# Queries and keys projected transposed in the second phase of a three-phase kernel

### What is the reference?

```python
def _layer(x, wqkv, qs, ksc, wo, lg, lb, w1, b1, w2, b2):
    h = shift_token(x)
    q, k, v = jnp.split(h @ wqkv, 3, axis=-1)
    q, k, v = (to_heads(q), to_heads(k), to_heads(v))
    q = l2norm(q) * qs
    k = l2norm(k) * ksc
    q, k = rotary_xpos(q, k)          # q*cos*scale + rotate_half(q)*sin*scale, k with 1/scale
    o = local_attention(q, k, v)      # softmax(8 q k^T, masked to 128 keys back) v
    x = x + o @ wo
    h = shift_token(x)
    h = (h - mu) / jnp.sqrt(var + 1e-05) * lg + lb
    h = h @ w1 + b1
    a, g = jnp.split(h, 2, axis=-1)
    return x + (a * jax.nn.gelu(g, approximate=False)) @ w2 + b2
```

### What does the change do?

In the second phase the weights of queries and keys become the stationary operand and the activations of both tiles the moving one, so that heads stand on the partitions and rows in the columns; the transposes of queries and keys and ScalarE's copies of them go. The weights' columns are ordered so that each head's two halves of 32 lie in two tiles: scores are then products over 32 partitions, two for each head. The sum of squares over a head runs through a 32x32 block transpose on VectorE (dve.transpose), a sum, and a second block transpose that spreads the inverse norm. GpSimd adds the halves, and writes the finished queries and keys straight into qT and kT. The rotation tables are no longer multiplied by the scales on GpSimd: the scales are per-partition scalars of VectorE's products. ScalarE scales the probabilities of the last four heads, which GpSimd did. The bias term of both gated layers is computed in the first phase on VectorE, by multiplying and summing against the transposed weights, and the 88 matmuls of one column go. The first phase loads the first rows ahead of its constants. ORDER_A and ORDER_B are new on all engines.

```diff
+            def shift(t, _):
+
+                if t not in SHIFT_PARTS:
+                    return
+                layer, part = SHIFT_PARTS[t]
+                dve.wait_ge(shift_in, 32)
+                dve.wait_ge(turned_in, 16 * layer + 16)
+                for n in part:
+                    dve.tensor_tensor_reduce(out=w1_turned[:, n, :], in0=w1_turned[:, n, :], in1=shift_b[:, layer, :], scale=1.0, scalar=0.0,
+                                             op0=ALU.mult, op1=ALU.add, accum_out=raw["b1"][:, layer, n:n + 1]).then_inc(shift_done, 1)
+                if t == max(SHIFT_PARTS):
+                    dve.wait_ge(shift_done, B_LAYERS * B_IN)
+                    dve.tensor_tensor(raw["b1"][:], raw["b1"][:], b1_next[:], ALU.add).then_inc(shift_added, 1)
+                    dve.wait_ge(shift_added, 1)
...
-            ring.wait_drained(pe, PAIRS - 1, ("y", 0))
-            pe.wait_ge(raw_in, 160)
-            for n in range(B_IN):
-                for c in range(KC):
-                    ins = pe.matmul(ring.out(PAIRS - 1, ("y", 0), B_IN)[:, n:n + 1], raw["w1"][:, c, n * P:(n + 1) * P],
-                                    raw["gb"][:, 1, c:c + 1], start=(c == 0), stop=(c == KC - 1))
-            ins.then_inc(next_bias, 1)
...
-        rope_in = sb("rope_in", [P, 2, 2, 2, B_HD])
-        rope = sb("rope", [P, 2, 2, 2, B_HD])
+        rope = [sb(f"rope{k}", [P, 2, 2, 2 * P]) for k in range(2)]
-        hT_hi = [sb(f"hT_hi{b}", [P, KC, P], F32R) for b in both]
-        hT_lo = [sb(f"hT_lo{b}", [P, KC, P], F32R) for b in both]
-        qk_cos = [sb(f"qk_cos{b}", [P, 2, B_HEADS, B_HD]) for b in both]
-        qk_sin = [sb(f"qk_sin{b}", [P, 2, B_HEADS, B_HD]) for b in both]
-        squares = [sb(f"squares{b}", [P, 2 * B_HEADS]) for b in both]
-        r_norm = [sb(f"r_norm{b}", [P, 2 * B_HEADS]) for b in both]
-        qT = [sb(f"qT{b}", [P, pairs, P]) for b in both]
-        kT = [sb(f"kT{b}", [P, pairs, 2 * P]) for b in both]
+        hT_hi = sb("hT_hi", [P, KC, 2 * P], F32R)
+        hT_lo = sb("hT_lo", [P, KC, 2 * P], F32R)
+        qk_cos = [[sb(f"{of}_cos{m}", [P, 2, 2 * P]) for m in both] for of in "qk"]
+        qk_sin = [[sb(f"{of}_sin{m}", [P, 2, 2 * P]) for m in both] for of in "qk"]
+        blocks = sb("blocks", [P, 2 * P])
+        squares = [[sb(f"{of}_squares{m}", [P, B_HEADS]) for m in both] for of in "qk"]
+        r_norm = [[sb(f"{of}_r_norm{m}", [P, B_HEADS]) for m in both] for of in "qk"]
+        qT = sb("qT", [P, 2, 2, 2 * P])
+        kT = sb("kT", [P, 2, 2, B_KEYS])
...
+            def kmove(t, _):
...
+                ring.wait_full(sp, t, ("s3", 0))
+                sp.dma_start(kT[:, :, :, 0:P], kT[:, :, :, 2 * P:]).then_inc(k_moved, 16)
...
+            def halves(t, m, n):
+
+                pool.wait_ge(sq_ready[n][m], t + 1)
+                pool.tensor_tensor(qk_cos[n][m][:, 0, :], qk_sin[n][m][:, 0, :], qk_sin[n][m][:, 1, :], ALU.add).then_inc(half_ready[n][m], 1)
+
+            def invert_norm(t, m, n):
+
+                pool.wait_ge(squares_ready[n][m], t + 1)
+                pool.tensor_tensor(r_norm[n][m][:], squares[n][m][:], power[:, 0:B_HEADS], ALU.pow).then_inc(r_ready[n][m], 1)
+
+            def rotate(t, m, n):
+
+                ring.wait_drained(pool, t, ("qk"[n], m))
+                pool.tensor_tensor(qk_cos[n][m][:], qk_cos[n][m][:], qk_sin[n][m][:], ALU.add).then_inc(rotated[n][m], 1)
+
+            def finish(t, m, n):
+
+                pool.wait_ge(spread_ready[n][m], t + 1)
+                if t > 0:
+                    ring.wait_full(pool, t - 1, ("s3", 1))
+                    if n == 1:
+                        pool.wait_ge(k_moved, 16 * t)
+                to = kT[:, m, :, P:] if n else qT[:, m, :, :]
+                pool.tensor_tensor(to, qk_cos[n][m][:], qk_sin[n][m][:, 0:1, :].broadcast_to([P, 2, 2 * P]), ALU.mult)\
+                    .then_inc(qk_ready[n][m], 1)
...
+            def scale(t, b):
+
+                pool.wait_ge(r_sum_ready[b], 2 * t + 1)
+                for m in (0, 1):
                     p = probs[b][:, m, :, :, :]
                     r = r_sum[b][:, None, 2 * m:2 * m + 2, None].broadcast_to([P, B_BLOCKS, 2, B_HALF])
+                    pool.tensor_tensor(p, p, r, ALU.mult).then_inc(p_scaled[0][b], 1)
...
-            def turn_qk(t, b):
-
-                if t == 0:
-                    act.wait_ge(consts_ready, 7)
-                    act.wait_ge(weights_in, 64)
-                ring.wait_full(act, t, ("kT", b))
-
-                for job in ("s2", "s3"):
-                    ring.wait_last_full(act, t, (job, b))
-                act.wait_ge(k_moved[1 - b], 16 * t)
-                ring.read(t, act.activation(kT[b][:, :, P:2 * P], ring.out(t, ("kT", b), 512).rearrange("p (i q) -> p i q", i=pairs),
-                                          ACT.Copy), ("kT", b))
-                ring.wait_full(act, t, ("qT", b))
-                ring.read(t, act.activation(qT[b][:], ring.out(t, ("qT", b), 512).rearrange("p (i q) -> p i q", i=pairs),
-                                          ACT.Copy), ("qT", b))
...
+            def scale2(t, b):
+
+                act.wait_ge(r_sum_ready[b], 2 * t + 2)
+                for n in range(4, 8):
+                    p = probs[b][:, n // 2, :, n % 2, :]
+                    ins = act.activation(p, p, ACT.Copy, scale=r_sum[b][:, n:n + 1])
+                    if n % 2:
+                        ins.then_inc(p_scaled[1][b], 1)
...
-            def sums(t, b, n):
-
-                part = slice(n * B_HEADS, n * B_HEADS + B_HEADS)
-                dve.wait_ge(sq_ready[n][b], t + 1)
-                summed[t, b, n] = own.mark(dve.tensor_reduce(squares[b][:, part], qk_sin[b][:, n, :, :], AX.X, ALU.add))
-
-            def spin(t, b, n, job):
-
-                dve.wait_ge(rope_ready, t + 1)
-                x = ring.out(t, (job, b), B_INNER).rearrange("p (h d) -> p h d", d=B_HD)
-                halves = ring.out(t, (job, b), B_INNER).rearrange("p (h a d) -> p h a d", a=2, d=B_HD // 2)
-                sin_out = qk_sin[b][:, n, :, :].rearrange("p h (a d) -> p h a d", a=2)
-                cos = rope[:, b, 0:1, n, :].broadcast_to([P, B_HEADS, B_HD])
-                dve.tensor_tensor(qk_cos[b][:, n, :, :], x, cos, ALU.mult)
-                part = slice(n * B_HEADS, n * B_HEADS + B_HEADS)
-                own.after(summed[t, b, n])
-                dve.tensor_scalar(squares[b][:, part], squares[b][:, part], 1e-24, None, ALU.max)\
-                   .then_inc(squares_ready[n][b], 1)
-                for a in range(2):
-                    sin = rope[:, b, 1:2, n, a * 32:a * 32 + 32].broadcast_to([P, B_HEADS, 32])
-                    ins = dve.tensor_tensor(sin_out[:, :, a, :], halves[:, :, 1 - a, :], sin, ALU.mult)
-                ring.read(t, ins, (job, b))
...
+            def spin(t, m, n, job):
+
+                layer = t // PAIRS
+                if t == 0:
+                    dve.wait_ge(minus_ready, 1)
+                dve.wait_ge(half_ready[n][m], t + 1)
+                turned = own.mark(dve.transpose(blocks[:], qk_cos[n][m][:, 0, :]))
+                dve.wait_ge(rope_loaded[t % 2], 16 * (t // 2) + 16)
+                x = ring.out(t, (job, m), 512).rearrange("p (a q) -> p a q", a=2)
+                cos, sin = (rope[t % 2][:, n, a, :] for a in range(2))
+                scale = [qk_scale[:, layer, n, a:a + 1] for a in range(2)]
+                minus = qk_minus[:, layer, n:n + 1]
+
+                def scaled(to, a, by, table):
+                    return dve.scalar_tensor_tensor(out=to, in0=x[:, a, :], scalar=by, in1=table, op0=ALU.mult, op1=ALU.mult)
+
+                scaled(qk_cos[n][m][:, 1, :], 1, scale[1], cos)
+                own.after(turned)
+                summed = own.mark(dve.tensor_reduce(squares[n][m][:], blocks[:].rearrange("p (j d) -> p j d", d=B_QUAD), AX.X, ALU.add))
+                scaled(qk_cos[n][m][:, 0, :], 0, scale[0], cos)
+                own.after(summed)
+                dve.tensor_scalar(squares[n][m][:], squares[n][m][:], 1e-24, None, ALU.max).then_inc(squares_ready[n][m], 1)
+                scaled(qk_sin[n][m][:, 0, :], 1, minus, sin)
+                ring.read(t, scaled(qk_sin[n][m][:, 1, :], 0, scale[0], sin), (job, m))
+
+            def spread(t, m, n):
+
+                dve.wait_ge(r_ready[n][m], t + 1)
+                dve.wait_ge(rotated[n][m], t + 1)
+                dve.transpose(qk_sin[n][m][:, 0, :].rearrange("p (j d) -> p j d", d=B_QUAD),
+                              r_norm[n][m][:, :, None].broadcast_to([P, B_HEADS, B_QUAD])).then_inc(spread_ready[n][m], 1)
...
-            def bias(t, _):
-
-                if t == 0:
-                    pe.wait_ge(weights_in, 64)
-                    pe.wait_ge(early_in, 16)
-                    ring.wait_bank(pe, t, ("bias", 0))
-                    for n in range(n_in):
-                        for c in range(KC):
```

(105 more changed lines are left out.)

405 lines of the change are left out of this document (180 added, 225 removed).

### What did one profiled run look like?

One profiled execution on the slowest core, in us unless ns is written; L12 is line 12 of the kernel. 1 busy time (PEld: TensorE's weight loads), 2 busy tenths in 40 slices (PEclk: granted clock), 3 DMA queues, 4 the chain that ended last, 5 costly groups with the idle time before them and its releaser, 6 DMA issues. The chain is left out here.

```text
span 1060.9 us, 27790 instructions; the slowest of 8 cores (1053.2 to 1060.9 us)
## 1 busy us (share of the span) xinstructions
PE 963.7 (91%) x9750; PEld 869.6 (82%) x9750; DVE 752.4 (71%) x2617; ACT 708.6 (67%) x2018; POOL 643.6 (61%) x623
## 2 busy tenths in 40 slices
PE   4789999998888999999999999899999999668997
PEld 3678888898876788989888988889899999567886
DVE  2597888876356887787688768767876765379664
ACT  2668888887236687778777868787687753265530
POOL 1455656554166987776798678577866731446442
PEclk9689999999879999999999999999999999889999
DMA  6004332211141222232243323431222132522100
GB/s 154 23 23 78 109 103 70 71 42 32 40 120 56 82 80 68 61 87 84 72 120 86 106 83 89 131 89 53 81 81 81 36 93 84 171 81 79 51 1 20
DMA packets 92429, 81.43 MB, mean 77 GB/s; under 512 B 10306, under 2 KB 85124, under 8 KB 91524
## 3 DMA queue, kind: packets, MB, share of 16 engines
q1 hardware_dynamic: 82404, 73.15, 24.0%
q10 hardware_dynamic: 9504, 5.44, 2.0%
q0 software_dynamic: 384, 1.05, 0.3%
HBM read 52.66 MB, written 14.42 MB: 63 GB/s over the span
## 5 line engine op out<-in xcount | busy, mean ns | idle before, releaser
L1395 POOL TENSOR_TENSOR b_sb_probs<-b_sb_probs,b_sb_r_sum 128x384 f32<-128x384 f32 x128 | 107.4, 865 | 100.1 <-DVE b_sb_r_sum L1675 99.9
L1502 ACT ACTIVATE b_sb_probs<-b_sb_probs,b_sb_neg_top 128x192 f32<-128x192 f32 x256 | 113.1, 443 | 6.0 <-DVE b_sb_neg_top L1644 5.6
L589 ACT ACTIVATE a_probs<-a_probs,a_neg_top 128x128 f32<-128x128 f32 x256 | 99.0, 395 | 5.5 <-DVE a_neg_top L735 5.4
L61 PE MATMUL psum<-b_sb_fT_lo,b_sb_w_hi 128*128 128x256 f32 x352 | 101.2, 288 | 0.0
L63 PE MATMUL psum<-b_sb_fT_hi,b_sb_w_hi 128*128 128x256 f32 x352 | 98.4, 280 | 0.0
L62 PE MATMUL psum<-b_sb_fT_hi,b_sb_w_lo 128*128 128x256 f32 x352 | 98.3, 279 | 0.0
L496 POOL TENSOR_TENSOR a_probs<-a_probs,a_r_sum 128x512 f32<-128x512 f32 x64 | 65.3, 1042 | 52.6 <-DVE a_r_sum L759 50.1
L61 PE MATMUL psum<-b_sb_w_lo,b_sb_hT_hi 128*128 128x512 f32 x192 | 84.2, 438 | 5.0 <-DVE b_sb_qk_sin L1626 4.1
L62 PE MATMUL psum<-b_sb_w_hi,b_sb_hT_lo 128*128 128x512 f32 x192 | 76.8, 400 | 0.5 <-issue 0.5
L63 PE MATMUL psum<-b_sb_w_hi,b_sb_hT_hi 128*128 128x512 f32 x192 | 77.1, 402 | 0.0
L1644 DVE CUSTOM_DVE_ANT_0 b_sb_probs<-psum,b_sb_mask 128x192 f32<-128x192 f32 x256 | 73.4, 351 | 4.5 <-PE psum L1865 4.5
(11 more groups left out here) (325 smaller groups left out, 3651.3 us busy)
## 6 DMA issues: line engine op xcount, KB each, us to landing
Y<-b_sb_y SPq DMA_DIRECT2D x64, 128.0 KB, 2.1
b_sb_kT<-b_sb_kT SPq DMA_DIRECT2D x31, 256.0 KB, 3.5
b_sb_rope_in<-b_rope SPq DMA_DIRECT2D x16, 256.0 KB, 3.4
b_sb_res<-Y SPq DMA_DIRECT2D x32, 128.0 KB, 2.8
b_sb_v_far<-b_sb_v_own SPq DMA_DIRECT2D x64, 64.0 KB, 2.1
b_sb_x_f<-Y SPq DMA_DIRECT2D x64, 64.0 KB, 2.1
b_sb_res_f<-Y SPq DMA_DIRECT2D x32, 128.0 KB, 3.1
b_sb_h_in<-Y ACTq DMA_DIRECT2D x60, 64.0 KB, 2.1
```

What stands on the lines that cost most here:

```text
L61: pe.matmul(out, w_hi, x_lo, start=first, stop=False)
L589: ins = act.activation(probs[b][:, h, :], probs[b][:, h, :], ACT.Exp, bias=neg_top[b][:, h:h + 1], scale=-1.0, accum_out=row_sum[b][:, h:h ...
L1395: pool.tensor_tensor(p, p, r, ALU.mult)\
L1502: ins = act.activation(probs[b][:, n // 2, :, n % 2, :], probs[b][:, n // 2, :, n % 2, :], ACT.Exp, bias=neg_top[b][:, n:n + 1], scale=-1. ...
```

### How long did it take before?

| | us |
|---|---|
| Time, median of three runs | 1069.7 |
| Profiled execution, span of the slowest core | 1060.9 |
| TensorE (PE) busy | 963.7 (91%) |
| TensorE weight loads (PEld) busy | 869.6 (82%) |
| VectorE (DVE) busy | 752.4 (71%) |
| ScalarE (ACT) busy | 708.6 (67%) |
| GpSimd (POOL) busy | 643.6 (61%) |

### What was predicted before the run?

The prediction took TensorE to bound the second phase in steady state. From 1069.7 us it took 33 (transposes) + 14 (bias matmuls) - 8 (waits) - 1 (reductions) = 38 us, giving about 1032 us, range 1010 to 1058.

### Faster or slower?

New time over old: 1.0274, so slower.

The changed kernel takes 1104.6 us (median of 4 runs, 1090.9 to 1111.4), the kernel before beside it 1070.1 us (4 runs, 1064.4 to 1073.2). The ratio is 1.0274, with a 95% interval of 1.0207 to 1.0342. I had forecast 1032 us: the direction was wrong.

A forecast was written before the change was run, and what follows sets the result against it.

The forecast's parts named there:

- What was predicted of VectorE: Second phase: query and key work adds some 3 us a step, 27 to 30 of 33 us; waits return 8 us.
- The block transposes: VectorE's query and key work, second phase: two block transposes per tile and matrix, estimated at 0.35 us each.
- The transposes of queries and keys: TensorE, second phase: two groups of eight removed per step, 1.03 us each; 33 us off over sixteen steps.
- The scores: TensorE, second phase: 32 calls instead of 16 per tile on four 32-row groups, group's 1.53 us taken as unchanged.
- The projections in columns of 256: TensorE, second phase: pairs of 256 columns instead of single 512 keep the column count and cost nothing.
- The strongest way to a slower kernel: Second phase: 32-row scores don't overlap (+48 us), VectorE stalls TensorE: 1088 us; chance of slower by over 1%: 0.05.
- The bias matmuls: Head of second phase: 8.3 us plus 3.2 us of wait and a lower clock afterwards; removal saves 12 us.
- their tail in the first phase: The 44 bias matmuls ending the first phase take 6.7 us beside normalisation and stores; removal saves 2 us.
- the reductions in the first phase: The 22 bias reductions add about 8 us to VectorE in the first phase, of which 1 us is charged.

### Why was the prediction wrong?

**The main cause** is VectorE's job on a projected matrix of queries or keys. It grew from about 2.45 to 3.6 us, four times a step, and it holds a PSUM bank that TensorE needs for later groups: 8.18 us from the first matmul to the last product, where it had been 5.84. With the same change but that job cut to 2.06 us (no block transposes, one product less; "the short job" below) the kernel took 1064.5 us, level with the kernel before (ratio 1.000, 0.9965 to 1.0035), where the full change took 1.0274 times as long; the second phase took 599.2 us instead of 626.0.

**A second cause** is the start of the second phase. With only the first phase changed, which takes the bias matmuls away but leaves the old form of queries and keys, the second phase took 599.5 us; with the full change it took 26.5 us more. Of these the stretch up to the first scores has 17.0 (15.1 to 32.1), the next three steps 11.8, the twelve after them 4.6, and 6.4 come back at the end (each a median of the cores, so they add up only nearly). The short job takes 23 us from those twelve steps and only 5 from the start. So the long job ate the gain that the steps should have had, and the start added a loss of its own.

**What was predicted of VectorE:** its 3 us more a step would lift it from 27 to 30 us of a 33 us step, and 8 us in all would be lost to waits. This is the step that failed, in two ways. The size was too low: the jobs grew by 4.6 us a step (14.4 against 9.8), and VectorE as a whole from 155.55 to 182.15 us in 200. The block transposes took 0.43 us each, not 0.35, and the clamp, left out of the sum, grew from 0.27 to 0.46. And the price was set by the average load, as if there were slack up to a full engine. There was none for these jobs: in the kernel before, at 78% load, 47.5 us of extra products put into them made the second phase 49.2 us longer, with VectorE then at 81%. Taking VectorE work out elsewhere did nothing: with the low parts of the gated product cut to 16 columns, VectorE's load was as low as without the block transposes (171.93 and 171.21 us of 200), yet the second phase took 629.9 us against 610.6. The short job gave back 26.8 us (626.0 against 599.2). It is 0.4 us shorter than the job before the change, so the growth from 2.45 to 3.6 us alone cost less: in proportion about 20 us, an estimate from these figures, where 8 had been forecast. In the changed kernel the jobs' time is not passed on in full: 1.54 us less in each of 64 jobs, about 99 us of VectorE in all, gave those 26.8.

**Why a job's length should matter so much** is argued, not shown: TensorE takes the eight banks in turn and works in a fixed order, so one bank held longer stops all groups behind it. The bank's hold goes from 8.18 to 8.04 and 6.95 us as first the block transposes and then a product are left out, and a step between the third and the seventh from 34.94 to 34.99 and 33.45 us, which fits. Two things don't. With copies of the probabilities moved from VectorE to ScalarE the hold was 7.70 us and a step 35.60. And in steps 7 to 15 the block transposes cost 10 us, though the hold there goes only from 8.01 to 7.81 us without them. So the hold alone does not set the step, and what passes the job's length on stays open.

**The transposes of queries and keys** were put at 2 x 1.03 us a step, 33 us in all. That read the durations of two records. From the start of each group to that of the next they took 1.58 us a step, 25 us in all. The step fell by only 0.6 us (35.54 to 34.94) with the change. With the short job it fell by 2.1 us, to 33.45.

**The scores** on four groups of 32 rows were assumed to cost what they did on two of 64, and did: 2.96 against 2.92 us a step. The projections in columns of 256 were assumed to cost nothing. Their matmuls do start 0.12 us apart, but all projections of a step took 9.56 us instead of 9.00, and 8.69 with the short job: so most of the excess is waiting and not columns. The strongest way to a slower kernel was named as scores that don't overlap, with stalls by VectorE besides; the first half is refuted, the second is what happened.

**The bias matmuls** at the head were put at 12 us, their tail in the first phase at 2, and the reductions in the first phase at a cost of 1. Measured with the first phase alone changed: the head 9.3 us shorter, of which 6.1 were left at the end of the second phase, the first phase 6.6 us longer, no change of the total (1075.9 us, ratio 1.0005). The forecast was 13 us net. Whether the 22 reductions (7.9 us of VectorE) or the new order make the first phase longer is open.

**The start of the second phase was not in the sum at all.** Before, the first scores of a tile need the queries and keys of that tile; now all four matrices, of both tiles, must be projected, rotated, normalised and scaled first. The head is the time from the first transposes of the phase to its first scores. With the bias matmuls gone from it in both cases, the old one took 15.1 us and the new one 32.1, 17 us more, and 30.9 even with the short job. First scores of the two kernels on core 0, the one with only the first phase changed and then the full change:

```profile
315.60 2.84 PE L1882 MATMUL psum<-b_sb_kT,b_sb_qT 64*64 64x192 f32 x32 [0.69 <-ACT b_sb_qT L1530]
```

```profile
297.60 0.69 PE L1838 MATMUL psum<-c_ident,b_sb_h_in 128*128 128x128 f32 x2 [11.13 <-DMA c_ident<-ident]
298.08 4.90 PE L71 MATMUL psum<-b_raw_w 128*128 128x128 f32 x22
302.77 0.64 PE L1838 MATMUL psum<-c_ident,b_sb_h_in 128*128 128x128 f32 x2
...
330.04 2.87 PE L1897 MATMUL psum<-b_sb_kT,b_sb_qT 32*64 32x192 f32 x64 [16.13 <-POOL b_sb_qT L1405]
```

GpSimd in the same stretch, the first and the last operation of its unbroken work ahead of those scores:

```profile
309.76 1.65 POOL L1390 TENSOR_TENSOR b_sb_k_r_norm<-b_sb_k_squares,b_sb_power 128x8 f32<-128x8 f32 x1 [0.43 <-DVE b_sb_k_squares L1659]
...
328.69 1.25 POOL L1405 TENSOR_TENSOR b_sb_qT<-b_sb_q_cos,b_sb_q_sin 128x512 f32<-128x512 f32 x1
```

TensorE stands idle for 16.13 us ahead of the first scores, while GpSimd works without a gap from 309.76 to 329.94 us on the norms, sums and products of all four matrices. One of them is long in itself, the last power: 3.16 us instead of 1.65, beside a subtraction of VectorE that splits weights.

```profile
321.51 2.04 DVE L1799 TENSOR_TENSOR b_sb_w_lo<-b_raw_w,b_sb_w_hi 128x1536 fp32r<-128x1536 f32 x1
```

```profile
321.89 3.16 POOL L1390 TENSOR_TENSOR b_sb_q_r_norm<-b_sb_q_squares,b_sb_power 128x8 f32<-128x8 f32 x1
```

TensorE, idle since its last transposes ended at 313.9 us, was granted 0.50, the 1.2 GHz level, from 320 to 332 us, and the first tile's scores take 2.87 us where the second's take 1.56. With only the first phase changed the first scores took 2.84 us, at 0.50 too (315 to 319 us), so the level is no part of the difference. Of the 17 us, moving the 22 filler matmuls (298.08 us, they compute nothing that is used) ahead of both tiles' transposes gave 2.3 back, and a product in place of GpSimd's power 2.9; the rest was not taken apart. This head is why the short job only reaches level: its steps 3 to 15 take 408.9 us instead of the 428.2 before the change, and its head and first steps give 16.0 of those 19.3 us back (126.4 against 110.4), with the first phase's 6 us on top; 4.5 us come back after the last scores, where less work is left.

### What carries over to other kernels?

When work moves from a busy engine to one with slack, ask which buffer the new work holds and who takes that buffer next: here, in the kernel before, slack of 22% in the average was worth nothing for jobs that hold PSUM banks of an engine that works in a fixed order. Read what a group costs from its start to the start of the next, not from its record. And put the chain ahead of the first step into the sum as a term of its own: batching two tiles into one operand makes the first result wait for both.

### What did the runs show of the hardware?

A small operation of VectorE on SBUF can wait for the end of a GpSimd operation. Timeline of VectorE and then GpSimd, core 0 after:

```profile
508.69 0.16 DVE L1659 TENSOR_SCALAR b_sb_k_squares<-b_sb_k_squares 128x8 f32<-128x8 f32 x1
...
511.04 0.82 DVE L1659 TENSOR_SCALAR b_sb_q_squares<-b_sb_q_squares 128x8 f32<-128x8 f32 x1
```

```profile
508.92 1.65 POOL L1390 TENSOR_TENSOR b_sb_k_r_norm<-b_sb_k_squares,b_sb_power 128x8 f32<-128x8 f32 x1 [0.28 <-DVE b_sb_k_squares L1659]
510.54 1.29 POOL L1395 TENSOR_TENSOR b_sb_k_cos<-b_sb_k_cos,b_sb_k_sin 128x512 f32<-128x512 f32 x1
```

The same clamp of 8 columns takes 0.16 us with GpSimd idle, and 0.82 us when a GpSimd operation is under way: it ends at 511.86, just after GpSimd's at 511.83. Over the eight cores after, none of the 101 clamps that began with GpSimd idle took more than 0.17 us. Of the 411 that began during a GpSimd operation 264 took more than 0.25 us, and 263 of those ended within 0.1 us of that operation's end. Its mean is 527 ns for queries, and 273 ns before the change. The subtraction that makes the low parts went from 592 to 767 ns, and cut to 16 columns it still took 418 ns. The Trainium skill, "SBUF — State Buffer", section "🔬 SBUF: two separate sides", says that VectorE, in a two-port mode or with two inputs in SBUF, and GpSimd share a pair of SBUF ports by an exclusive lock, held for a whole instruction, and that the other one blocks until it is free. The trace agrees for the clamp above as to the waiting: 0.66 us, to within 0.03 us of the end of GpSimd's operation. That the clamp, with one input in SBUF, ran in such a mode no run here shows. The last power at the start of the second phase, 3.16 us instead of 1.65 beside a subtraction of VectorE with two inputs in SBUF, points the same way: it ends at 325.05, 1.50 us after that subtraction's end at 323.55.

Products on 32 partitions overlap. A tile's 64 score records on groups of 32 rows took 1.56 us, its 32 records on groups of 64 rows 1.53 us. Matmuls of 256 columns on all rows start 0.12 us apart; by that 64 of 192 columns, one after the other, would take about 5.8 us, an estimate. The Trainium skill, "TensorEngine Tiling (Array Packing)", section "Theoretical Speedup", gives up to 4 times for a dimension of 32 and up to 2 times for 64; the trace agrees that halving the rows doubles the overlap, with twice as many calls in the same time.
